# The last sequence's closing heads written out in an order of their own

## The chip, the cores and the metric

One NeuronCore of a Trainium2 chip runs the whole program. The metric is the device time of one execution in microseconds (us), the median of three runs. PE is the matrix engine (TensorE), DVE the VectorE, ACT the ScalarE, POOL the GpSimd engine, SP the engine that issues most DMAs.

## The reference

Eight sequences of 256 tokens, width 256. Layer norm, causal attention with 16 heads of 128 and rotary positions, a residual; then layer norm again, a router that picks 2 of 8 experts for each token, the experts' gated products (width 176), a shared expert of width 352, and a residual:

```python
x = x + _L0_attn_ref(_layernorm(x, axis=-1), L0_attn_wq, L0_attn_wk, L0_attn_wv, L0_attn_wo)
x = x + _L0_ffn_ref(_layernorm(x, axis=-1), L0_ffn_gate_w, L0_ffn_w1, L0_ffn_w3, L0_ffn_w2, L0_ffn_sw1, L0_ffn_sw3, L0_ffn_sw2)
# within the second: topk_w, topk_idx = jax.lax.top_k(scores, K); topk_w = topk_w / jnp.sum(topk_w, ...)
# y_all = einsum(silu(x @ w1[e]) * (x @ w3[e]), w2[e]);  shared = silu(x @ sw1) * (x @ sw3) @ sw2
# return (y + shared).reshape(hidden_states.shape)
```

## The kernel before, in words

Every fp32 product is made of three products of halves ("hi" and "lo"): ACT copies a PSUM result to the hi half, DVE subtracts it from PSUM for the lo half, PE multiplies (helper `three`, L652). The order of the work on each engine is written out by hand, and semaphores tie the engines together.

The attention runs over sequences b = 0 to 7 and heads h = 0 to 15 (`sequence` on each engine). One head on PE is: `transpose_probs(h)` (three transposes of the normalised probabilities, L692), `scores(h+2)` (L685 and L652), `project(h+4)`, half of a value product, `attend(h)` (L652 and L701), `output(h-1)`. Around it DVE does `probs_lo`, `invert`, `mask_and_max`, the two rotary products (L1020, L1027) and `att_lo`; POOL does the rotary sum (`rope_sum`, L480) and the lo half `low` (L1642); ACT does the hi copies, `normalise` and `exps`. Heads 12 to 15 of the last sequence have no projection of a next head, so PE has less to do in them.

While sequence b runs, the router of sequence b-1 is worked off in its heads: PE `turn_rows` in head 4 (four transposes, L793), `gate_scores` in head 5, `ranks` in head 10; DVE `compare`, `rows_rank`, `places`, `reduce_both` in heads 6, 8, 10, 11; POOL `address` in head 12 and four indirect DMAs (`send`, L1761) that scatter the token rows to the lists of the experts. The router's PSUM tiles share banks 3 and 4 with the scores, so PE waits for `max_done` of the head whose scores stood there.

In the closing heads of the last sequence two things are filled in. The shared expert's first products for row tiles 0 to 2: `up_s(t, u)`, six products of 352 columns (u = 0 the gate, u = 1 the other factor), which need the hi half (`rows_high`, ACT) and the lo half (`rows_low`, DVE, L1193) of the tile; then `silu_s` (ACT, L1518), `mult_s` (DVE, L1199), `turn_s` (three transposes on PE, L846), `high_s`, `low_s` (L1205), `down_s` (nine products) and `add_s`. All `up_s` use banks 0 and 1 in turn, so `up_s(1, 0)` waits for `silu_s(0)` and `up_s(1, 1)` for `mult_s(0)`:

```python
elif t == S1:
    pe.wait_ge(acts_e_done, NJ - 1)
else:
    pe.wait_ge(sil_s_done, t)
```

And the first list of expert tiles (`plan_tiles(0, part)`, small DVE steps that wait for each other). SP loads expert weights that overwrite attention weights from head 11 on (L570, L606), and a tile's rows (`tile_in`, L583) once the list is done and all sends of sequences 0 to 6 have landed.

Then comes a loop over 39 expert tiles j (NF = 21 in the first list, 18 in the late one): PE `turn_x(j+1)`, `up_e(j)`, `turn_e(j-1)`, `down_e(j-2)`. `turn_x(j)` waits for `low_x(j-1)` on DVE (L1217), because its PSUM tile is single. The last sequence's own residual and router are worked off inside it, at the tiles that TURN, GATE and RANK name; the late list follows at j = RANK+2 to RANK+8, and tile 21 is the first that needs it. The remaining shared-expert tiles and the sums come last.

## Time and profile before

| | us |
|---|---|
| median of 3 runs (lowest, highest) | 745.26 (744.4, 746.28) |
| the profiled execution's own time | 743.42 |
| its span | 741.6 |
| PE, DVE, ACT, POOL busy in it | 716.5, 629.1, 535.0, 513.0 |

Times in views count from the start of the span. A line of a timeline gives start, duration, engine, source line, operation, tiles, and in brackets the idle time before it with what ended it. Matmuls are pipelined: the time one takes on PE is read from the start of the next, not from its duration.

### The profile page before, as it was taken

Reading aid. Unit: us, or ns where it says so; the run is one execution under the profiler, and the core shown is the slowest. Engines: PE = TensorE matmul, PEld = TensorE weight load, DVE = VectorE, ACT = ScalarE, POOL = GpSimd, SP = SyncE. Lnnn points to the kernel's source line nnn. Section 1 sums busy time; section 2 is a strip of 40 time slices with the busy share of each in tenths; the row PEclk is TensorE's granted clock in tenths of the full one; section 3 lists DMA queues with packets and bytes.
Section 4 is the critical chain, followed back from the end, with each engine's and each line's share of the span. In section 5 each row is a group of like instructions: output and inputs, shape, how many; then the busy total and the mean of one; then the engine's idle time right before and its main releaser. Section 6 shows DMA issues by size and latency. Waiting matters only on the chain.

```text
span 741.6 us, 16481 instructions
## 1 busy us (share of the span) xinstructions
PE 716.5 (97%) x5481; PEld 686.0 (93%) x5481; DVE 629.1 (85%) x1787; ACT 535.0 (72%) x1683; POOL 513.0 (69%) x536
## 2 busy tenths in 40 slices
PE   4899999999999999999999999999999989999998
PEld 4787999999999999999999999999999979999997
DVE  5898889998998889889989988989898956866567
ACT  5788777777777777777777777777677755666564
POOL 5878667777777777877787778777866724544554
PEclk9999999999999999999999999999999999999999
DMA  6554202331323133213321321130454364344392
GB/s 209 141 170 142 95 25 94 124 132 35 107 107 117 44 111 111 104 45 126 110 93 41 137 104 60 37 106 30 142 194 176 138 214 134 120 130 132 104 310 82
DMA packets 49484, 85.92 MB, mean 116 GB/s; under 512 B 8440, under 2 KB 40152, under 8 KB 47800
## 3 DMA queue, kind: packets, MB, share of 16 engines
q1 hardware_dynamic: 45352, 73.44, 29.8%
q0 software_dynamic: 4048, 11.42, 4.3%
q8 instruction: 45, 0.74, 0.4%
q14 instruction: 39, 0.32, 0.1%
HBM read 60.12 MB, written 44.59 MB: 141 GB/s over the span
## 4 chain that ended last, share of the span: by engine, by line
PE 83%; DVE 8%; ACT 4%; POOL 2%; issue 2%; DMA 1%; SPq 0%; ACTq 0%; POOLq 0%; DVEq 0%
PE bank L652 64%; PE bank L692 5%; PE bank L685 3%; PE bank L701 3%; DVE work L1027 2%; PE bank L890 1%; PE bank L871 1%; DVE work L1020 1%; ACT work L1437 1%; PE bank L800 1%; POOL work L480 1%; DVE w_lo L994 1%; PE bank L846 1%; ACT w_hi L1420 1%; PE bank L907 1%
## 5 line engine op out<-in xcount | busy, mean ns | idle before, releaser
L1642 POOL TENSOR_TENSOR qkt_lo<-work,qkt_hi 128x512 fp32r<-128x512 f32 x128 | 166.0, 1297 | 84.3 <-ACT qkt_hi L1430 84.3
L480 POOL TENSOR_TENSOR work<-work 128x512 f32<-128x512 f32 x127 | 165.2, 1301 | 47.3 <-DVE work L1027 44.2
L1027 DVE TENSOR_TENSOR work<-bank,sinn 64x512 f32<-64x512 f32 x256 | 176.1, 688 | 3.4
L1430 ACT CAST qkt_hi<-work 128x512 fp32r<-128x512 f32 x128 | 79.6, 622 | 96.3 <-POOL work L480 94.4
L652 PE MATMUL bank<-xnt_hi,w_lo 128*128 128x256 f32 x512 | 146.3, 286 | 2.1 <-DVE xnt_lo L1058 2.1
L652 PE MATMUL bank<-xnt_lo,w_hi 128*128 128x256 f32 x512 | 145.8, 285 | 0.0
L652 PE MATMUL bank<-xnt_hi,w_hi 128*128 128x256 f32 x512 | 145.8, 285 | 0.0
L1437 ACT ACTIVATE work<-work,bias 128x128 f32<-128x128 f32 (+1 forms) x256 | 112.7, 441 | 0.0
L1020 DVE TENSOR_TENSOR work<-bank,cosn 128x512 f32<-128x512 f32 x128 | 88.1, 688 | 18.9 <-PE bank L652 18.5
L652 PEld LDWEIGHTS bank<-xnt_hi,w_lo 128*128 128x128 f32 x512 | 98.8, 193 | 2.9 <-DVE xnt_lo L1058 2.9
L652 PEld LDWEIGHTS bank<-xnt_hi,w_hi 128*128 128x128 f32 x512 | 99.1, 194 | 0.0
L652 PEld LDWEIGHTS bank<-xnt_lo,w_hi 128*128 128x128 f32 x512 | 99.1, 193 | 0.0
L652 PE MATMUL bank<-w_hi,att_lo 128*128 128x256 f32 x256 | 82.8, 323 | 0.0
L652 PE MATMUL bank<-w_hi,xnt_hi 128*128 128x512 f32 (+1 forms) x256 | 81.5, 359 | 0.0
L1036 DVE CUSTOM_DVE_ANT_0 work<-bank,mask 128x128 f32<-128x128 f32 (+1 forms) x256 | 78.7, 345 | 1.1 <-PE bank L652 1.1
L652 PE MATMUL bank<-w_hi,xnt_lo 128*128 128x512 f32 (+1 forms) x192 | 72.1, 376 | 3.2 <-ACT work L1518 2.0
L652 PE MATMUL bank<-w_lo,att_hi 128*128 128x256 f32 x256 | 72.3, 282 | 0.0
L652 PE MATMUL bank<-w_hi,att_hi 128*128 128x256 f32 x256 | 72.0, 281 | 0.0
L1053 DVE TENSOR_TENSOR att_lo<-bank,att_hi 128x256 fp32r<-128x256 f32 x128 | 54.1, 422 | 19.6 <-ACT att_hi L1470 17.0
L1048 DVE TENSOR_TENSOR pt_lo<-bank,pt_hi 128x256 fp32r<-128x256 f32 x128 | 53.4, 417 | 13.8 <-ACT pt_hi L1455 12.8
L692 PE MATMUL bank<-ident,work 128*128 128x128 f32 x384 | 63.1, 273 | 0.7 <-ACT work L1443 0.6
L1443 ACT ACTIVATE work<-work,rinv 128x256 f32<-128x256 f32 x128 | 63.3, 495 | 0.0
(191 smaller groups left out, 2124.3 us busy)
## 6 DMA issues: line engine op xcount, KB each, us to landing
rows_by_expert<-in_zero_t SPq DMA_DIRECT2D x17, 1028.0 KB
weights_split<-stage SPq DMA_DIRECT2D x40, 176.0 KB, 1.9
w_lo<-weights_split SPq DMA_DIRECT2D x4, 1408.0 KB, 10.3
w_lo<-results_by_token SPq DMA_DIRECT2D x16, 256.0 KB, 5.1
w_lo<-rows_by_expert SPq DMA_DIRECT2D x24, 128.5 KB, 2.2
w_hi<-weights_split SPq DMA_DIRECT2D x2, 1536.0 KB, 6.7
stage<-in_L_ffn_w SPq DMA_DIRECT2D x32, 88.0 KB, 2.2
weights_split<-stage SPq DMA_DIRECT2D x20, 128.0 KB, 1.9
```

Source lines behind the costliest of these rows:

```text
L480: eng.tensor_tensor(roped[:, a], rope_cos[:, a], rope_sin[:, a], ALU.add).then_inc(rope_add, 1)
L652: mm = pe.matmul(out, lhs[a], rhs[b], start=start and n == 0, stop=stop and n == 2, skip_group_check=more)
L692: mm = pe.transpose(p_t[:, k, :], prob[h % 2][:, k * P:(k + 1) * P], ident[:, :])
L1020: nc.vector.tensor_tensor(rope_cos[:, a], p_qk[a][:, :, :], c, ALU.mult)
L1027: op = nc.vector.tensor_tensor(rope_sin[lo:lo + 64, a], p_qk[a][hi:hi + 64, :, :], sn, ALU.mult)
L1036: nc.vector.tensor_tensor_reduce(prob[a][:, cols], p_s[a][:, t, keys], mask[:, m], -SCALE, BIG, ALU.add, ALU.min, bias[:, a, t:t + 1]).the ...
L1048: nc.vector.tensor_tensor(pts[1][:, :, :], p_t[:, 0:2, :], pts[0][:, :, :], ALU.subtract).then_inc(pt_lo, 1)
L1053: nc.vector.tensor_tensor(att[a][1][:, :], p_o[:, a, :], att[a][0][:, :], ALU.subtract).then_inc(o_lo, 1)
L1430: nc.scalar.copy(qkt[a][0][:, :, :], roped[:, a]).then_inc(qkt_hi, 1)
L1437: nc.scalar.activation(prob[a][:, c], prob[a][:, c], ACT.Exp, bias=bias[:, a, t:t + 1], scale=-1.0, accum_out=rsum[:, a, t:t + 1]).then_in ...
L1443: nc.scalar.activation(prob[a][:, P:3 * P], prob[a][:, P:3 * P], ACT.Copy, scale=rinv[:, a, 1:2]).then_inc(prob_done, 1)
L1642: nc.gpsimd.tensor_tensor(qkt[a][1][:, :, :], roped[:, a], qkt[a][0][:, :, :], ALU.subtract).then_inc(qkt_lo, 1)
```

## The change

- PE's `sequence` of the last b ends after head 11, and a `closing` of its own follows. In it `up_s(0,0)` stands between the scores and the attend of head 12, `up_s(0,1)` behind the transposes of head 13, both of tile 1 behind those of head 14, `up_s(2,0)` behind those of head 15, `up_s(2,1)` ahead of the last output. `turn_s` and `down_s` of all three tiles move behind the last output; the first expert product `up_e(0)` stands among them.
- The three tiles' first products get banks of their own: (0, 1), (2, 3), (4, 5). They wait for the attention to be done with these banks, no longer for `silu_s` and `mult_s`.
- ACT does `silu_s(0)` and its table load only behind the hi copy of head 15's probabilities; before, in head 13.
- The first list's steps stand in other gaps on DVE, after `mask_and_max` and ahead of `att_lo`.
- In the last sequence the router of sequence 6 runs one head earlier (`soon`), with the banks swapped. The first two sends are issued in head 11, the last two in head 12.
- The rotary sum of head 15 goes from POOL to DVE.
- The last sequence's residual and router start later inside the tile loop: TURN, GATE, RANK from 1, 2, 7 to 3, 4, 9; `residual`, `rows_stats`, `rows_mv` stand at j = 0 ahead of `low_x(2)`, `rows_norm` at j = 2. The late list moves to j = 11 to 17. POOL's order of `results_out` and the last sends is shifted by two tiles.

```diff
-TURN, GATE, RANK = 1, 2, 7
+TURN, GATE, RANK = 3, 4, 9
...
-        p_turn = [cut(3, P), cut(7, P)]
+        p_turn = [cut(a, P) for a in (3, 4, 7)]
...
-        p_us = [bank[0], bank[1]]
+        def p_us(t, u):
+            return bank[((0, 1), (2, 3), (4, 5))[t][u] if t < S1 else 1 - u]
...
-                for h in range(N):
+                soon = int(b is LAST)
+                for h in range(12 if b is LAST else N):
...
-                    if b is not FIRST and h in (4, 5):
+                    if b is not FIRST and h + soon in (4, 5):
                         pe.wait_ge(max_done[1], j0 + h + 3)
...
+                probs(12)
+                pe.wait_ge(qkt_lo, j0 + 15)
+                scores(14)
+                up_s(0, 0)
+                pe.wait_ge(v_lo, B * G)
+                pe.wait_ge(v_hi, B * 2 * G)
+                attended(12)
+                finished(11)
+                probs(13)
+                up_s(0, 1)
+                pe.wait_ge(qkt_lo, j0 + 16)
+                scores(15)
+                attended(13)
+                finished(12)
+                probs(14)
+                up_s(1, 0)
+                up_s(1, 1)
+                attended(14)
+                finished(13)
+                probs(15)
+                up_s(2, 0)
+                attended(15)
+                finished(14)
+                up_s(2, 1)
+                finished(15)
...
+                    elif t == 1:
+                        pe.wait_ge(v_hi, B * 2 * G)
+                    elif t == 2:
+                        pe.wait_ge(max_done[1], B * N)
...
-            up_s(2, 1)
-            down_s(0)
+            closing()
             pe.wait_ge(first_plan_done, 2)
...
             turn_x(0)
+            turn_s(0)
+            turn_s(1)
+            pe.wait_ge(experts_in, 16 * (2 * G - 1))
+            up_e(0, e[0])
+            down_s(0)
             turn_s(2)
             down_s(1)
...
+                    if h == 11 and b is LAST:
+                        dve.wait_ge(rope_mul, B * N)
+                        dve.wait_ge(rope_add, B * N - 1)
+                        rope_sum(nc.vector, N - 1)
...
+                probs_then_inverse(14)
+                plan_tiles(0, 4)
+                plan_tiles(0, 5)
+                plan_tiles(0, 6)
+                attended(14)
+                probs_then_inverse(15)
+                nc.vector.memset(acts_e[:, :, I:], 0.0)
+                mult_s(0)
+                attended(15)
+                mult_s(1)
...
-                mult_e(j)
-                if 0 <= j < 2:
+                if j == 0:
+                    residual(LAST)
+                    rows_stats(B, LAST)
+                    rows_mv(B)
+                else:
+                    mult_e(j)
+                if j < 2:
                     add_s(j + 1)
...
+                probs_high(15)
+                silu_s(0)
+                attended(15)
+                silu_s(1)
...
+                        if b is LAST and h == 11:
+                            send(xn2[:, 1, :], 0, 1)
+                        if b is LAST and h == 12:
+                            second_place(b)
+                            pool.wait_ge(own_done, 3 * b - 1)
+                            send(xn2[:, 0, :], 1, 0)
+                            send(xn2[:, 1, :], 1, 1)
...
-                pool.wait_ge(ye_cp, 8 + n)
+                pool.wait_ge(ye_cp, 10 + n)
```

PE, head 14 of the last sequence, from the products behind its transposes to the first product of `attend(14)` (L652 with 352 columns is `up_s`, L846 `turn_s`); before:

```order
L652 MATMUL bank<-w_hi,xnt_lo 128x352 [waits sil_s_done,xs_lo]
L652 MATMUL bank<-w_hi,xnt_hi 128x352 x2
L652 MATMUL bank<-w_hi,xnt_lo 128x352
L652 MATMUL bank<-w_hi,xnt_hi 128x352 x2
L846 MATMUL bank<-ident,work 128x128 [waits v_hi,acts_s_done]
L846 MATMUL bank<-ident,work 128x128
L846 MATMUL bank<-ident,work 96x128
L652 MATMUL bank<-w_hi,xnt_lo 128x352 [waits acts_s_done]
L652 MATMUL bank<-w_hi,xnt_hi 128x352 x2
L652 MATMUL bank<-w_hi,xnt_lo 128x352
L652 MATMUL bank<-w_hi,xnt_hi 128x352 x2
L652 MATMUL bank<-pt_hi,v_lo 128x256 [waits pt_lo]
```

and now (L653 is the helper):

```order
L653 MATMUL bank<-w_hi,xnt_lo 128x352 [waits v_hi,xs_lo]
L653 MATMUL bank<-w_hi,xnt_hi 128x352 x2
L653 MATMUL bank<-w_hi,xnt_lo 128x352
L653 MATMUL bank<-w_hi,xnt_hi 128x352 x2
L653 MATMUL bank<-w_hi,xnt_lo 128x352 [waits max1]
L653 MATMUL bank<-w_hi,xnt_hi 128x352 x2
L653 MATMUL bank<-w_hi,xnt_lo 128x352
L653 MATMUL bank<-w_hi,xnt_hi 128x352 x2
L653 MATMUL bank<-pt_hi,v_lo 128x256 [waits pt_lo]
```

The transposes of `turn_s(0)` are gone from here, and the products of tile 1 wait for the value tile and the row maxima in place of the silu and the product of tile 0.

POOL, heads 11 and 12 of the last sequence (L480 and L481 are `rope_sum`, L1742 and L1859 `address`, L1642 and L1749 `low`, L1761 and L1878 `send`); before, from the rotary sum of head 15 on:

```order
L480 TENSOR_TENSOR work<-work 128x512 [waits s_ps,rope_mul]
L1742 CAST slot<-red 128x4 [waits cleared,red_done]
L1743 TENSOR_TENSOR gaps<-red 128x2
L1642 TENSOR_TENSOR qkt_lo<-work,qkt_hi 128x512 [waits qkt_hi]
L1761 DMA rows_by_expert<-xn,slot 18432x257 [waits routed,own_done]
L1761 DMA rows_by_expert<-xn,slot 18432x257
L1753 TENSOR_SCALAR xn<-own 128x2 [waits scattered]
L1761 DMA rows_by_expert<-xn,slot 18432x257 [waits own_done]
```

and now, from the rotary sum of head 14 on:

```order
L481 TENSOR_TENSOR work<-work 128x512 [waits s_ps,rope_mul]
L1859 CAST slot<-red 128x4 [waits cleared,red_done]
L1860 TENSOR_TENSOR gaps<-red 128x2
L1749 TENSOR_TENSOR qkt_lo<-work,qkt_hi 128x512 [waits qkt_hi]
L1878 DMA rows_by_expert<-xn,slot 18432x257 [waits routed,own_done]
L1878 DMA rows_by_expert<-xn,slot 18432x257
L1749 TENSOR_TENSOR qkt_lo<-work,qkt_hi 128x512 [waits qkt_hi]
L1870 TENSOR_SCALAR xn<-own 128x2 [waits scattered]
L1878 DMA rows_by_expert<-xn,slot 18432x257 [waits own_done]
```

Two sends now stand ahead of the lo half of head 15, where before that lo half stood ahead of the first send; the rotary sum of head 15 is gone.

DVE, the start of the tile loop (L1217 and L1288 are `low_x`, L1213 and L1284 `add_s`, L1222 and L1293 `mult_e`, L1136 and L1208 `residual`); before:

```order
L1213 TENSOR_TENSOR resid<-resid,bank 128x256 [waits ys_ps]
L1217 TENSOR_TENSOR qkt_lo<-bank,qkt_hi 128x256 [waits xe_hi]
L1153 TENSOR_SCALAR xn<-resid,mv,rstd 128x256 [waits rstd2_done]
L1153 TENSOR_SCALAR xn<-resid,mv,rstd 128x256
L1205 TENSOR_TENSOR v_lo<-bank,v_hi 128x256 [waits as_hi]
L1205 TENSOR_TENSOR v_lo<-bank,v_hi 96x128
L1217 TENSOR_TENSOR qkt_lo<-bank,qkt_hi 128x256 [waits xe_hi]
L1222 TENSOR_TENSOR work<-work,bank 128x176 [waits sil_e_done]
L1213 TENSOR_TENSOR resid<-resid,bank 128x256 [waits ys_ps]
L1217 TENSOR_TENSOR qkt_lo<-bank,qkt_hi 128x256 [waits xe_hi]
```

and now:

```order
L1288 TENSOR_TENSOR qkt_lo<-bank,qkt_hi 128x256 [waits xe_hi]
L1208 TENSOR_TENSOR resid<-resid,bank 128x512 [waits y_ps]
L1213 BN_STATS stats<-resid 128x6 [waits resid_done]
L1213 BN_STATS stats<-resid 128x6
L1219 BN_AGGR mv<-stats 128x2 [waits stats2_done]
L1219 BN_AGGR mv<-stats 128x2
L1284 TENSOR_TENSOR resid<-resid,bank 128x256 [waits ys_ps]
L1288 TENSOR_TENSOR qkt_lo<-bank,qkt_hi 128x256 [waits xe_hi]
L1293 TENSOR_TENSOR work<-work,bank 128x176 [waits sil_e_done]
```

The last sequence's residual and its statistics now stand between `low_x(1)` and `low_x(2)`; before, they were done ahead of this piece, and only the normalisation (L1153) stands in it.

## Rows read from the trace of the kernel before

**Rows 1.** Part 1 of the page: busy time of the engines.

```profile
PE 716.5 (97%) x5481; PEld 686.0 (93%) x5481; DVE 629.1 (85%) x1787; ACT 535.0 (72%) x1683; POOL 513.0 (69%) x536
```

**Rows 2.** PE's waits from 580 us on: engine, line, what it waited for, total, times, longest.

```profile
PE bank L652 <- ACT work L1518: 2.0, 1, 2.0
PE bank L652 <- DVE xnt_lo L1193: 1.1, 2, 0.9
PE bank L652 <- DVE pt_lo L1048: 0.9, 1, 0.9
PE bank L846 <- DVE work L1199: 0.5, 1, 0.5
```

**Rows 3.** Timeline of PE in head 3 of the last sequence.

```profile
551.59 0.39 PE L652 MATMUL bank<-pt_hi,v_lo 128*128 128x256 f32 x1
```

**Rows 4.** Timeline of DVE there.

```profile
552.07 0.08 DVE L1036 DVE_READ_ACCUMULATOR2_ANT bias<- 128x1 f32 x1
```

**Rows 5.** Timeline of PE, closing heads 12 to 15.

```profile
589.44 0.49 PE L692 MATMUL bank<-ident,work 128*128 128x128 f32 x3
589.76 0.39 PE L685 MATMUL bank<-work 128*128 128x128 f32 x2
...
594.36 0.39 PE L685 MATMUL bank<-work 128*128 128x128 f32 x2
...
594.94 0.33 PE L652 MATMUL bank<-w_hi,xnt_lo 128*128 128x352 f32 x1
...
601.92 0.49 PE L846 MATMUL bank<-ident,work 128*128 128x128 f32 x3
602.16 0.41 PE L652 MATMUL bank<-w_hi,xnt_lo 128*128 128x352 f32 x1
...
603.21 0.28 PE L652 MATMUL bank<-pt_hi,v_lo 128*128 128x256 f32 x1
...
603.71 0.37 PE L652 MATMUL bank<-w_hi,att_lo 128*128 128x256 f32 x1
...
604.51 0.49 PE L692 MATMUL bank<-ident,work 128*128 128x128 f32 x3
```

**Rows 6.** Timeline of PE, `down_s(2)` and the transposes of tile 2.

```profile
615.25 0.28 PE L652 MATMUL bank<-w_hi,v_lo 128*128 128x256 f32 x1
...
616.33 0.38 PE L871 MATMUL bank<-ident,stage 128*128 128x128 f32 x2
```

**Rows 7.** Groups of DVE's instructions in the first 60 us: the one rotary sum there.

```profile
L480 DVE TENSOR_TENSOR work<-work 128x512 f32<-128x512 f32 x1 | 0.7, 691 | 0.0
```

**Rows 8.** Timelines of DVE and POOL at head 12: `rows_low(0)` and the rotary sum of head 15.

```profile
590.24 1.14 DVE L1193 TENSOR_TENSOR xnt_lo<-stage,xnt_hi 128x256 fp32r<-128x256 f32 x1
...
589.83 1.27 POOL L480 TENSOR_TENSOR work<-work 128x512 f32<-128x512 f32 x1 [1.36 <-DVE work L1027]
```

**Rows 9.** Timeline of ACT, from the hi copy of head 13 to `silu_s(0)`.

```profile
598.61 0.35 ACT L1470 CAST att_hi<-bank 128x256 fp32r<-128x256 f32 x1
...
600.27 0.46 ACT L1518 ACTIVATE work<-bank 128x352 f32<-128x352 f32 x1
```

**Rows 10.** Timelines of POOL and SP: second send, the step behind its landing, first tile load.

```profile
594.67 0.97 POOL L1761 DMA_INDIRECT rows_by_expert<-xn,slot  x1 [0.30 <-issue]
602.12 0.19 POOL L1753 TENSOR_SCALAR xn<-own 128x2 int32<-128x2 f32 x1 [6.48 <-DMA rows_by_expert<-xn,slot]
...
607.46 1.39 SPq L583 DMA_DIRECT2D stage<-rows_by_expert  x2
```

**Rows 11.** DMA issues from 585 to 660 us: KB each, median us from issue to landing.

```profile
stage<-rows_by_expert SPq DMA_DIRECT2D x10, 128.5 KB, 2.3
...
rows_by_expert<-xn,slot POOLq DMA_INDIRECT x6, 2.7
```

**Rows 12.** Timeline of DVE: the last residual, and what follows its statistics.

```profile
609.28 0.69 DVE L1136 TENSOR_TENSOR resid<-resid,bank 128x512 f32<-128x512 f32 x1 [1.07 <-PE bank L652]
...
610.95 0.58 DVE L1205 TENSOR_TENSOR v_lo<-bank,v_hi 128x256 fp32r<-128x256 f32 x2
```

More of the change, by code:

```diff
@@ L1355, in _ @@
                 sequence(b)
-            residual(LAST)
-            rows_stats(B, LAST)
-            rows_mv(B)
+            closing()
+            low_x(0)
+            low_s(0)
+            mult_s(2)
             low_s(1)
-            mult_s(2)
-            nc.vector.memset(acts_e[:, :, I:], 0.0)
+            mult_e(0)
             add_s(0)
-            low_x(0)
-            rows_norm(B, LAST)
             low_s(2)
@@ L1382, in _ @@
                 if j == RANK:
[L1383 removed]
+                    places(B, 2)
                 if j == RANK + 1:
@@ L1646, in sequence @@
                 j0 = b * N
-                for h in range(N):
-                    if b is not LAST or h + 3 < N:
+                soon = int(b is LAST)
+                for h in range(13 if b is LAST else N):
+                    if b is not LAST or h + 3 < N - 1:
                         pool.wait_ge(rope_mul, j0 + h + 4)
```

266 lines of the change are left out of this document (151 added, 115 removed).

## The prediction

> **What bounds the kernel now.** I read the page first, then the waits of PE, then PE's timeline in the closing heads, then the other engines where PE waits. PE is busy 97% of the span [rows 1], so time can only go where PE stands still or does needless work; no product is added or removed here. From 580 us on, PE waits in a handful of places and all lie in the closing heads and behind them [rows 2]: 2.0 for the first silu of the shared expert, 0.9 for the lo half of the first tile (of 1.1 in two waits), 0.9 for the lo half of head 13's probabilities, 0.5 for the product of tile 2. The reader should see that the heads have little PE work of their own here, so the chain from probabilities over ACT and DVE back to PE shows, and that the shared expert's products, which could cover it, themselves wait for ACT and DVE because they share two banks. I take the stretch from the transposes of head 12 (589.44 [rows 5]) to the end of `down_s(2)` (616.33 [rows 6]): 26.9 us.
>
> **The work in that stretch** is the same after the change, as the same instructions stand in it. By contiguous rows [rows 5, 6]: three transposes of probabilities 0.32 (589.44 to 589.76), scores 0.58 (594.36 to 594.94), `turn_s` 0.24, one `up_s` 1.05, one attend 0.50, one output 0.80 (601.92, 602.16, 603.21, 603.71, 604.51), `down_s` 1.08 (615.25 to 616.33). `turn_x`, two transposes, I take as two thirds of `turn_s`, 0.16; `up_e` has the products of `up_s`, 1.05. Counts: 4 x 0.32 + 2 x 0.58 + 6 x 1.05 + 4 x 0.50 + 5 x 0.80 + 3 x 0.24 + 3 x 1.08 + 2 x 0.16 + 1.05 = 20.1. So 6.8 of the 26.9 are waits and restarts.
>
> **The waits after the change,** walked through in the new order, each engine's queue by itself:
> - `up_s(0,0)` still waits for `rows_low(0)`: 0.9. The rotary sum of head 15 now stands ahead of it on DVE, 0.69 by the one such sum in the trace [rows 7]; but `rows_low(0)` took 1.14 before, stretched until POOL's rotary sum was over (589.83 + 1.27 [rows 8]), and that sum is gone. Its 256 columns cost about 0.4, so the two changes cancel.
> - Head 13's attend: `up_s(0,1)` and the scores, 1.05 + 0.58, stand ahead of it, more than the 0.9 wait. Gone. The wait for the silu (2.0) goes as tile 1 has banks 2 and 3; ACT's silu with its table load comes behind the last hi copy, while PE still has `up_s(2,0)`, attend, output, `up_s(2,1)` ahead of the last output. That is 1.05 + 0.50 + 0.80 + 1.05 = 3.4 from the start of `up_s(2,0)`, and the lo half of head 15's attend is ready about 0.15 before PE asks.
> - Head 15's attend waits for its lo half, covered by only one `up_s`: 0.2 (between nothing and the 0.9 of head 13 before; nearest to the former).
> - `up_e(0)` waits for the hi and lo half of tile 0. Two `turn_s` (0.48) cover a chain of transposes, ACT copy, DVE subtraction of about 1.2: 0.7.
> - `down_s(2)` is covered by `down_s(1)` and `turn_x(1)`, 1.24, for a chain of about 1.5: 0.25.
>
> Sum 2.05. The new stretch is 20.1 + 2.05 = 22.15, **4.75 shorter.**
>
> **What the change gives back.**
> - Head 3 of the last sequence, **0.6**. The router's transposes stood in head 4 and now stand in head 3, right before the attend, which started at 551.59 [rows 3]. They may start only when `mask_and_max` of head 5 is done, which on DVE in this head was at 552.07 + 0.08 = 552.15 [rows 4], late because the normalisation of head 2 stands ahead of it. 552.2 - 551.6 = 0.6, and PE is bound in these heads, so nothing later absorbs it. Zero would need DVE earlier; nothing ahead of it changes.
> - Start of the tile loop, **0.8.** `turn_x(3)` needs `low_x(2)`, and on DVE the residual with its statistics, 610.95 - 609.28 = 1.67 [rows 12], `add_s(1)` and `low_x(2)` itself, about 0.4 each by half of the 0.69, now lie between `low_x(1)` and it: 2.45. `low_x(1)` ends about 1.1 behind PE's `turn_x(1)`; so 3.55 on that side. PE has 0.25 + 1.08 + 0.16 + 1.05 + 0.16 = 2.7. Before, the residual was done while PE had `down_s(0)` to do. Bounds: 0 if DVE's queue is early, 1.67 for the whole block; 0.8 by the sum.
> - `turn_rows` at tile 3, **0.15** (behind `rows_norm`, which now follows two lo halves), and tile 21, **0.1**: the late list is done at j = 17, not 15, which leaves about 3.2 us to its first use, for one SP step and a load of 2.3 [rows 11]; between nothing and a tile's 2.0 (0.16 + 1.05 + 0.16 and a `down_e` like an attend).
> - The tile list's steps on DVE, the order of sends and results on POOL in the loop, and the other router steps cost nothing: they keep their distance to what needs them, and cover by PE's products is as before. If it went, each would show as a wait of PE in the loop, of which there is none now [rows 2].
>
> Together 1.65, so **3.1 saved.** The profiled execution took 743.42 for a span of 741.6: 740.3. The median before is 1.84 higher, 745.26; from it, **742.2.**
>
> **The first tile's rows** (`x_got(0)`) are the one transfer that comes close, and I cost it at nothing. PE wants them some 15.8 us behind head 12's transposes (the 22.15 less the blocks from `turn_x(0)` on). POOL's lo half of head 14 ended 1.36 before 589.83 [rows 8], so the first two sends start about 0.8 before and 0.5 behind those transposes. In the clear a send lands in 2.7 [rows 11]; next to the weight loads the second send landed 6.48 behind the end of its issue, 0.97 + 6.48 = 7.45 [rows 10]. From the step behind that landing to the first tile load 5.34 passed (602.12 to 607.46 [rows 10]), with two sends in the clear. The first pair now runs ahead of the weights: step at +3.4. The second pair runs among them: 3.4 + 5.34 + (7.45 - 2.7) = 13.5, and 2.3 to land: 15.8. No wait, with nothing to spare.
>
> **Rivals.**
> 1. *Both pairs of sends are held by the weight loads.* Then the step is at 0.5 + 7.45 = +8.0, the load at 8.0 + 5.34 + 4.75 = 18.1, the rows at 20.4: PE stands 4.6 before `turn_x(0)`, and everything behind waits too. 4.6 - 3.1 = 1.5 slower, **746.8.** It decides from rows later than +18.9. For: both sends of the same pair were slow before. Against: the second send is issued about as long before the weights move as a send in the clear takes. 0.08.
> 2. *The table load costs more than it shows.* Between ACT's copy (ending at 598.96) and the silu (600.27) lie 1.31 [rows 9]. If the switch took as long once more, 1.31, in its new place, the lo half of head 15's attend, ready 0.15 ahead, would be 1.2 late: 1.9 saved, **743.4.** Against: in the rows nothing is left between copy and silu that the load does not fill. 0.05. The Trainium skill (ScalarE: Activation LUTs, What ACT_TABLE_LOAD costs) states about 1.28 us for the load and about 1.38 more for a drain, at every change of set; by it this is the result, and the row here shows only the load.
> 3. *DVE's rotary sum waits for POOL's second send.* It would end about 1.2 later, with `rows_low(0)` and `up_s(0,0)`: **743.4.** For: the stretched `rows_low(0)` [rows 8]. Against: there POOL did a sum, not a send. 0.05. The Trainium skill (SBUF — State Buffer, the shared port of VectorE and GpSimd) says that a VectorE instruction with two inputs in SBUF is blocked for the whole of a GpSimd instruction that reads SBUF. By that rule the 1.14 is explained, the trace agrees, and it would hold here if a send counts as one.
> 4. *The late list slips by a tile:* 2.0 lost at tile 21, **744.2.** 0.07.
> 5. *The two new waits (0.6, 0.8) and the 0.15 do not come,* because DVE is earlier than I count: **740.6.** 0.13.
>
> **How the numbers follow.** My forecast, 2.3 to 4.0 saved, has 0.62. About 0.3%, 2.2 us, is what a measurement of this kernel can tell from no change. Faster by more: 0.58 of the forecast (its lower edge falls short) and rival 5: 0.71. Within: the rest of the forecast, rivals 2 to 4, half of rival 1: 0.25. Slower: the other half of rival 1, 0.04. The range reaches from a little below rival 5 to a little above rival 4, with the 0.8 by which medians differ: 740.0 to 744.8. Rival 1 and the far tails are left out.
>
> **What would show it.** Right: in the closing heads no wait of PE for the silu; waits of about 0.9 before `up_s(0,0)`, 0.7 before `up_e(0)`, 0.8 for `low_x(2)` before tile 3, and a new one of 0.6 in head 3, ended by the row maxima; `down_s(2)` ending about 4.1 earlier than 616.33. Wrong: a wait of PE for the rows of tile 0 (rival 1), one for the lo half of head 15's attend (rival 2), one above 1.5 before `up_s(0,0)` (rival 3), one at tile 21 (rival 4), or none in head 3.

## The result, and the profile after

The changed kernel takes 742.68 us (median of 7 runs, 742.07 to 744.08) against 745.39 for the kernel before in the same runs (7 runs, 744.35 to 746.28): ratio 0.9966, 95% interval 0.9955 to 0.9978. That is 2.7 us less, between 1.7 and 3.4. The profiled execution of the changed kernel took 742.33 for a span of 740.4. It was 0.45 us later than the profiled execution of before already ahead of the first changed place, so I compare stretches, not absolute times.

Part 1 of the page after; DVE has one instruction more and POOL one fewer, the rotary sum of head 15:

```profile
PE 716.4 (97%) x5481; PEld 686.1 (93%) x5481; DVE 628.8 (85%) x1788; ACT 535.8 (72%) x1683; POOL 511.4 (69%) x535
```

PE's waits from 530 to 742 us (engine, line, what it waited for, total, times, longest):

```profile
PE bank L908 <- DMA stage<-rows_by_expert: 1.0, 1, 1.0
PE bank L653 <- DVE xnt_lo L1265: 0.7, 1, 0.7
PE bank L823 <- DVE bias L1077: 0.5, 1, 0.5
PE bank L908 <- DVE qkt_lo L1288: 0.5, 1, 0.5
PE bank L653 <- DVE v_lo L1276: 0.4, 1, 0.4
PE bank L653 <- issue: 0.4, 1, 0.4
PE bank L823 <- DVE xn L1225: 0.2, 1, 0.2
```

Against [rows 2], the waits for the silu (2.0), for head 13's lo half (0.9) and for the product of tile 2 (0.5) are gone. In order, the rows above are: the rows of tile 0; the lo half of the shared expert's first tile; the row maxima in head 3; `low_x(2)` ahead of `turn_x(3)`; an old one near the end of the program; `up_e(0)`; the router's transposes at tile 3. The first was not forecast.

Timelines of PE, ACT, POOL, SP and DVE in the same execution (start, duration, engine, line, operation, tiles, idle time before it and what ended it):

```profile
552.64 0.66 PE L823 MATMUL bank<-ident,xn 128*128 128x128 f32 x4 [0.54 <-DVE bias L1077]
...
590.44 0.49 PE L693 MATMUL bank<-ident,work 128*128 128x128 f32 x3
...
592.20 0.43 PE L653 MATMUL bank<-w_hi,xnt_lo 128*128 128x352 f32 x1 [0.69 <-DVE xnt_lo L1265]
...
602.86 0.38 PE L653 MATMUL bank<-pt_hi,v_lo 128*128 128x256 f32 x1
...
607.10 0.44 PE L908 MATMUL bank<-ident,stage 128*128 128x128 f32 x2 [1.01 <-DMA stage<-rows_by_expert]
607.38 0.82 PE L883 MATMUL bank<-ident,work 128*128 128x128 f32 x6
608.61 0.42 PE L653 MATMUL bank<-w_lo,qkt_lo 128*128 x1 [0.41 <-issue]
...
612.51 0.39 PE L653 MATMUL bank<-w_hi,v_lo 128*128 128x256 f32 x1
...
613.68 0.38 PE L908 MATMUL bank<-ident,stage 128*128 128x128 f32 x2
...
615.76 0.44 PE L908 MATMUL bank<-ident,stage 128*128 128x128 f32 x2 [0.52 <-DVE qkt_lo L1288]
...
602.37 1.28 ACT L1619 ACT_TABLE_LOAD   x1
603.66 0.47 ACT L1619 ACTIVATE work<-bank 128x352 f32<-128x352 f32 x1
...
589.99 1.06 POOL L1878 DMA_INDIRECT rows_by_expert<-xn,slot  x1 [0.17 <-issue]
591.36 0.97 POOL L1878 DMA_INDIRECT rows_by_expert<-xn,slot  x1 [0.30 <-issue]
...
597.59 0.19 POOL L1870 TENSOR_SCALAR xn<-own 128x2 int32<-128x2 f32 x1 [3.92 <-DMA rows_by_expert<-xn,slot]
...
599.49 0.97 POOL L1878 DMA_INDIRECT rows_by_expert<-xn,slot  x1 [0.30 <-issue]
...
605.00 3.44 SPq L584 DMA_DIRECT2D stage<-rows_by_expert  x4
...
590.79 0.69 DVE L481 TENSOR_TENSOR work<-work 128x512 f32<-128x512 f32 x1
...
591.73 0.41 DVE L1265 TENSOR_TENSOR xnt_lo<-stage,xnt_hi 128x256 fp32r<-128x256 f32 x1
...
613.31 0.68 DVE L1208 TENSOR_TENSOR resid<-resid,bank 128x512 f32<-128x512 f32 x1
...
615.28 0.42 DVE L1288 TENSOR_TENSOR qkt_lo<-bank,qkt_hi 128x256 fp32r<-128x256 f32 x1
```

The stretch of the prediction, from the transposes of head 12 (590.44) to the end of `down_s(2)` (613.68), is now 23.24 us, 3.65 less than the 26.89 of [rows 5, 6]; 4.75 was forecast. What is missing is the 1.01 before `turn_x(0)`. Read the chain behind it backwards: SP loads the rows at 605.00, as the last send has landed; POOL could issue the last two sends only behind 597.59, as the first pair had landed 3.92 after POOL ran out of other work. In front of the stretch head 3 cost 0.55. Behind it the distance to before shrinks from 2.65 at `turn_x(2)` to 1.45 from tile 6 on (1.9 at tiles 9 and 10, as the router's ranks now stand two tiles later): 1.2 lost at the start of the tile loop. So these two executions show 3.65 - 0.55 - 1.2 = 1.9 saved; the medians say 2.7. (The later start takes 0.45 of this, and 0.25 goes behind PE's last product; that leaves the 1.2 by which the spans differ.)

### The profile page after: what moved, and what is told of

Read it like the earlier page. It is cut to its first block, busy times and chain, and to the rows that moved or that the text cites. A ratio compares the mean times of both kernels' runs of the same rounds, so it can differ in the third digit from the quotient of the medians.

```text
span 740.4 us, 16481 instructions
## 1 busy us (share of the span) xinstructions
PE 716.4 (97%) x5481; PEld 686.1 (93%) x5481; DVE 628.8 (85%) x1788; ACT 535.8 (72%) x1683; POOL 511.4 (69%) x535
## 4 chain that ended last, share of the span: by engine, by line
PE 72%; DVE 11%; POOL 6%; ACT 4%; DMA 3%; issue 3%; SPq 0%; POOLq 0%; DVEq 0%; ACTq 0%
PE bank L653 55%; PE bank L693 4%; DVE work L1068 4%; PE bank L686 3%; POOL work L481 3%; PE bank L702 3%; DMA rows_by_expert<-xn,slot 2%; POOL qkt_lo L1749 2%; DVE work L1061 2%; PE bank L908 1%; PE bank L927 1%; DVE work L1077 1%; PE bank L830 1%; ACT work L1513 1%; DVE w_lo L1035 1%
## 5 line engine op out<-in xcount | busy, mean ns | idle before, releaser
L1749 POOL TENSOR_TENSOR qkt_lo<-work,qkt_hi 128x512 fp32r<-128x512 f32 x128 | 166.0, 1297 | 83.4 <-ACT qkt_hi L1506 83.2
L481 POOL TENSOR_TENSOR work<-work 128x512 f32<-128x512 f32 x126 | 164.0, 1302 | 46.8 <-DVE work L1068 44.0
L653 PE MATMUL bank<-xnt_hi,w_lo 128*128 128x256 f32 x512 | 146.2, 286 | 2.2 <-DVE xnt_lo L1099 2.2
L653 PE MATMUL bank<-xnt_hi,w_hi 128*128 128x256 f32 x512 | 145.7, 284 | 0.0
L653 PE MATMUL bank<-xnt_lo,w_hi 128*128 128x256 f32 x512 | 145.6, 284 | 0.0
L653 PEld LDWEIGHTS bank<-xnt_hi,w_lo 128*128 128x128 f32 x512 | 98.7, 193 | 3.1 <-DVE xnt_lo L1099 3.0
L653 PEld LDWEIGHTS bank<-xnt_hi,w_hi 128*128 128x128 f32 x512 | 99.1, 194 | 0.0
L653 PEld LDWEIGHTS bank<-xnt_lo,w_hi 128*128 128x128 f32 x512 | 99.0, 193 | 0.0
L653 PE MATMUL bank<-w_hi,att_lo 128*128 128x256 f32 x256 | 82.6, 323 | 0.0
L653 PE MATMUL bank<-w_hi,xnt_hi 128*128 128x512 f32 (+1 forms) x256 | 81.5, 359 | 0.0
L653 PE MATMUL bank<-w_hi,xnt_lo 128*128 128x512 f32 (+1 forms) x192 | 72.0, 375 | 0.7 <-DVE xnt_lo L1265 0.7
L653 PE MATMUL bank<-w_lo,att_hi 128*128 128x256 f32 x256 | 72.2, 282 | 0.0
L653 PE MATMUL bank<-w_hi,att_hi 128*128 128x256 f32 x256 | 71.9, 281 | 0.0
```

The costliest lines, as they stand in the source:

```text
L481: eng.tensor_tensor(roped[:, a], rope_cos[:, a], rope_sin[:, a], ALU.add).then_inc(rope_add, 1)
L653: mm = pe.matmul(out, lhs[a], rhs[b], start=start and n == 0, stop=stop and n == 2, skip_group_check=more)
L1749: nc.gpsimd.tensor_tensor(qkt[a][1][:, :, :], roped[:, a], qkt[a][0][:, :, :], ALU.subtract).then_inc(qkt_lo, 1)
```

## The experiments

Theory: the closing heads gain because tiles have banks of their own and products stand where waits were; what came out short is the transfer of tile 0's rows; the two places given back, head 3 and `turn_x(3)`, are DVE being late. All edits are to the changed kernel, and "later" or "earlier" is counted from the transposes of head 12 of each execution.

### Banks or order?

`e2_two_banks` keeps the order and takes the banks back:

```diff
-            return bank[((0, 1), (2, 3), (4, 5))[t][u] if t < S1 else 1 - u]
+            return bank[u if t < S1 else 1 - u]
...
                 attended(13)
+                silu_s(0)
                 rows_high(2)
...
                 attended(14)
+                silu_s(1)
                 probs_high(15)
-                silu_s(0)
                 attended(15)
-                silu_s(1)
```

> Starting from the changed kernel, the new order stays but the first products of the shared expert's tiles share banks 0 and 1 again, and silu and product of tiles 0 and 1 stand in heads 13 and 14 on ACT and DVE, as before the change. Theory A (most of the gain is the banks: without them tile 1 waits for silu and product of tile 0): PE waits about 2.1 us for ACT's silu before up_s(1,0) (the copy of head 13 and the table load end near 600.2, PE asks near 598.05) and about 0.5 for the product before up_s(1,1); the wait of 1.0 for the first tile's rows goes, as PE comes later; net 1.6 slower than the changed kernel, about 744.3. Rival B (the gain is the order alone: the products as cover and the turning of the tiles moved behind the last output): no silu wait above 0.5, 742.7.

Measured 744.83 (10 runs), ratio to the kernel before 1.0 (0.9988 to 1.0012). PE's waits:

```profile
PE bank L653 <- ACT work L1613: 2.8, 2, 1.9
...
PE bank L902 <- DMA stage<-rows_by_expert: 0.5, 1, 0.5
```

The waits for the silu are back, 1.9 before `up_s(1,0)` and 0.85 before `up_e(0)`, which here waits for the silu of tile 2. With them the whole gain is gone by the medians, 2.15 (five of the ten executions also had less clock, see the paragraph on the size below). In the traces the stretch is 25.30 (589.88 to 615.18), 2.06 longer than in the changed kernel: the order alone still takes 1.6 off the 26.9 of before, about what the change gives back in head 3 and in the tile loop, and the banks take off the other 2.06. (Silu and product of two tiles moved as well, as the shared banks force them to.) The wait for tile 0's rows shrank only to 0.5, though PE asked 2.1 later: the rows came 1.6 later too.

### What holds the rows of tile 0?

Three edits of the sends, and two of the loads beside them. `e3_second_buffer` gives the last two sends a copy of the rows, so that they need not wait for the first two; `e4_router_not_early` puts the router, and so the sends, one head later; `e8_pool_sum` puts the rotary sum back on POOL, ahead of the sends; `e5_weights_held` holds the last weight loads until the sends have landed; `e6_small_pieces` cuts these loads.

```diff
# e3_second_buffer
+                        nc.scalar.copy(second[:, :, 0:D], xn2[:, :, 0:D]).then_inc(second_done, 1)
...
-                            second_place(b)
+                            pool.wait_ge(second_done, 1)
+                            nc.gpsimd.tensor_scalar(second[:, :, D].bitcast(I32), own[:, :], 1.0, 1.0, ALU.add,
+                                                    ALU.mult).then_inc(own_done, 1)
...
-                            send(xn2[:, 0, :], 1, 0)
-                            send(xn2[:, 1, :], 1, 1)
+                            send(second[:, 0, :], 1, 0)
+                            send(second[:, 1, :], 1, 1)
# e4_router_not_early
-                soon = int(b is LAST)
+                soon = 0
...
# e8_pool_sum: off DVE, and on POOL ahead of the first send
-                        rope_sum(nc.vector, N - 1)
...
+                            if b is LAST:
+                                pool.wait_ge(rope_mul, B * N)
+                                rope_sum(nc.gpsimd, N - 1)
# e5_weights_held, SP ahead of the last group's loads
+                    sp.wait_ge(scattered, 64 * SEQS)
# e6_small_pieces, for the two large loads (step = 512)
...
+                for at in range(lo, hi, step):
+                    to = min(at + step, hi)
+                    sp.dma_start(whl[a][:, at:to].bitcast(F32), w_d[a, :, at:to]).then_inc(done, 16)
```

> Starting from the changed kernel, the last two sends for sequence 6 read a copy of the rows of their own (ACT makes it in head 8, 512 columns), so that they no longer wait for the landing of the first two. Theory A (the 1.0 us before turn_x(0), by which the closing stretch came out longer than forecast, is the second pair of sends, started late behind the landing of the first pair): send 3 starts near 593.9 instead of 598.06, all have landed by 602.5 even at 6 us each, tile 0 is there before PE asks, the wait is gone, and the stretch from the transposes of head 12 to the end of down_s(2) is 22.2 instead of 23.24; 741.7. Rival B (the weight loads hold all of these transfers, whenever they start): the sends land at the same time as now, near 604.3, and the wait stays at 1.0; 742.7. Rival C (the copy on ACT delays head 8): PE waits 0.3 or more in heads 8 and 9, which eats part of the gain.

> Starting from the changed kernel, the router of sequence 6 runs again in the heads in which it ran before (transposes in head 4, sends behind the lo half of head 15). Theory A (the one head earlier buys time for the rows of tile 0, at the price of the 0.5 in head 3): the wait in head 3 is gone, the first send starts 3 to 4 us later, and by the distances of the kernel before the rows of tile 0 land about 19.6 us behind the transposes of head 12, near 609.5: PE waits about 4 us before turn_x(0); net 2.4 slower than the changed kernel, 745.1, so that nothing is left of the gain. Rival B (later sends run after the weight loads and land in 2.7 us, so the rows come hardly later): wait of 1.0 to 1.5 and 0.5 gained in head 3: 742.2 to 742.7.

> Starting from the changed kernel, the rotary sum of head 15 goes back from DVE to POOL, ahead of the first send. Theory A (its place on DVE frees POOL for the sends, and on DVE it costs what the stretched lo half of tile 0 did): POOL's first send starts 1.3 us later, the wait before turn_x(0) grows from 1.0 to 2.0 or 2.3, and the wait before up_s(0,0) stays within 0.3 of 0.7, as rows_low(0) takes about 1.1 instead of 0.41 again; about 743.9. Rival B (the sum on DVE delays rows_low(0), and the sends end with the weight loads whenever they start): wait before up_s(0,0) near zero, wait for the rows as now, 742.0.

> Starting from the changed kernel, SP issues the last group of weight loads (3.1 MB) only when all sends for sequence 6 have landed. Theory A (the sends are slow because they run among these loads): without them a send lands in about 2.7 us, the step behind the first pair comes near 594.7 instead of 597.59, all sends have landed near 599.7, the rows of tile 0 near 602.5, and the wait before turn_x(0) is gone; the weights then arrive 8 to 9 us later than now, near 608, about when up_e(0) asks for them, so the time stays between 741.7 and 743.5. Rival B (the sends are slow for a reason of their own, as the scatter to many rows or POOL's descriptors): step still near 597.6, sends landing in 5 us and more; the wait for the rows stays, that for the weights comes on top: 744 or more.

> Starting from the changed kernel, the two large loads of the last group (8 and 11 KB in one packet for each partition) are cut into 10 loads of 512 columns (2 KB a packet). Theory A (the queues take turns packet by packet, so that a send's packets of 1 KB wait behind large ones): the sends land in 3 to 4 us instead of 5 to 6, the step behind the first pair comes 2 us earlier, near 595.6 against 597.59, the wait before turn_x(0) is gone, 741.7. Rival B (the DMA engines' bytes are shared evenly or the engines are simply full, whatever the size): landings and the wait as now, 742.7, or a little more for the ten issues on SP.

`e3_second_buffer`: 742.08 (5 runs), ratio to before 0.9962 (0.9948 to 0.9976). No wait before `turn_x(0)`, and the stretch is 22.25 (591.03 to 613.28), where 22.15 had been forecast without that wait. No wait shows in heads 8 and 9. POOL and SP in it:

```profile
594.94 0.99 POOL L1887 DMA_INDIRECT rows_by_expert<-stage,slot  x1 [0.28 <-POOL stage L1805]
...
604.16 2.82 SPq L586 DMA_DIRECT2D stage<-rows_by_expert  x4
```

The sends started 3.7 earlier (594.94 against 598.06, less the 0.59 by which this execution is later), but the rows were loaded only 1.4 earlier (604.16 against 605.00). Both theories had a part: starting earlier helps, but beside the loads the sends then take longer to land (the last one 6.9 in `e10_three`, which has the same sends, against 4.74 in the changed kernel).

`e4_router_not_early`: 745.97 (10 runs), ratio 1.0016 (1.0007 to 1.0026). Head 3's wait is gone, the rows came at 609.39 where 609.5 was expected. But the time is 3.3 above the changed kernel, not 2.4. PE's timeline, then the windows of the same execution (window, time, then busy time and instructions of PE, PEld, DVE, ACT, POOL, then the granted clock, DMA share, GB/s):

```profile
609.39 0.69 PE L909 MATMUL bank<-ident,stage 128*128 128x128 f32 x2 [3.59 <-DMA stage<-rows_by_expert]
609.87 1.49 PE L884 MATMUL bank<-ident,work 128*128 128x128 f32 x6
```

```profile
604.00:608.00 4.00, 1.80 (x13) 1.59 (x12) 1.13 (x3) 0.45 (x2) 0.52 (x2) 0.99 0.13 39
...
610.00:612.00 2.00, 2.00 (x10) 1.78 (x9) 1.11 (x4) 1.62 (x6) 0.00 (x0) 0.50 0.67 174
...
614.00:616.00 2.00, 2.00 (x16) 2.00 (x16) 0.45 (x2) 0.53 (x2) 0.00 (x0) 0.81 0.70 193
```

While PE stood these 3.6 us its granted clock fell to half (0.50, the 1.2 GHz level), near 608, and it came back near 614.8, 5.4 us after PE had resumed. The six transposes of the turned tiles took 1.49 instead of 0.82, and from `turn_x(0)` to `turn_x(1)` 6.90 passed instead of 5.05 (609.39 to 616.29, 607.10 to 612.15). So in this execution that wait cost 3.6 and 1.85 more. Without the one head by which the router runs earlier, nothing is left of the gain.

`e8_pool_sum`: 747.92 (one run). I had expected 743.9.

```profile
PE bank L908 <- DMA stage<-rows_by_expert: 3.6, 1, 3.6
PE bank L653 <- DVE xnt_lo L1261: 0.9, 1, 0.9
```

```profile
591.40 1.28 POOL L481 TENSOR_TENSOR work<-work 128x512 f32<-128x512 f32 x1 [1.02 <-DVE work L1068]
592.84 1.06 POOL L1877 DMA_INDIRECT rows_by_expert<-xn,slot  x1 [0.17 <-issue]
...
603.35 0.19 POOL L1869 TENSOR_SCALAR xn<-own 128x2 int32<-128x2 f32 x1 [6.85 <-DMA rows_by_expert<-xn,slot]
...
591.70 1.25 DVE L1261 TENSOR_TENSOR xnt_lo<-stage,xnt_hi 128x256 fp32r<-128x256 f32 x1
```

Theory A holds on DVE: `rows_low(0)` is stretched again, to 1.25, until 0.27 behind the end of POOL's sum (592.95, 592.68), and the wait before `up_s(0,0)` is 0.9, within the 0.3 of 0.7. But the sum waits 1.02 for its product on POOL, the first send starts 2.3 later, falls in the middle of the weight loads, and the step behind the first pair comes 5.2 later. The lo half of head 15 is late as well, and the long wait halves PE's clock again. Undoing this one move costs 5 us in this execution, more than the whole gain, and nearly all of it through the sends that stand behind the sum on POOL: 2.6 of longer wait and 1.9 through the clock.

`e5_weights_held`: 747.15 (one run). POOL and SP:

```profile
595.54 0.19 POOL L1871 TENSOR_SCALAR xn<-own 128x2 int32<-128x2 f32 x1 [1.14 <-DMA rows_by_expert<-xn,slot]
...
597.30 0.97 POOL L1879 DMA_INDIRECT rows_by_expert<-xn,slot  x1 [0.30 <-issue]
...
599.99 0.32 SPq L571 DMA_DIRECT2D w_hi<-weights_split  x1
...
603.77 2.84 SPq L584 DMA_DIRECT2D stage<-rows_by_expert  x4
```

That settles what slows the sends. Without the loads beside them the step comes 2.8 earlier (595.54 less 0.75, against 597.59), and the last send has landed within 2.7 of its start (597.30 to 599.99), where it took 4.74 in the changed kernel. DVE and POOL did the same work at that time as in the changed kernel, so it is not the issuing that was slow. My time was wrong: the loads of the tiles' rows now stood behind 3.1 MB of weights in SP's queue, and PE waited 4.1 for them.

`e6_small_pieces`: 742.86 (8 runs), ratio 0.9971 (0.996 to 0.9982), no change against the changed kernel.

```profile
PE bank L911 <- DMA stage<-rows_by_expert: 0.7, 1, 0.7
```

```profile
596.58 0.19 POOL L1873 TENSOR_SCALAR xn<-own 128x2 int32<-128x2 f32 x1 [2.63 <-DMA rows_by_expert<-xn,slot]
...
605.03 2.83 SPq L587 DMA_DIRECT2D stage<-rows_by_expert  x4
```

The first pair lands 1.3 earlier with the small packets, but the tile load comes only 0.25 earlier. (The Trainium skill, DMA: Bandwidth & Descriptors, "Queues, rings and completion order", states that a DMA engine takes turns between queues packet by packet; the earlier landing of the first pair agrees with it.) For the last send the gain is gone: it landed 5.92 behind its start, where it took 4.74 in the changed kernel.

### Head 3

`e1_head3` puts the router's transposes behind the output of head 2:

```diff
-                        if h + soon == 4:
-                            turn_rows(b, soon)
...
                         output((h - 1) % N)
+                    if b is LAST and h == 3:
+                        pe.wait_ge(max_done[1], j0 + h + 3)
+                        turn_rows(b, soon)
```

> Starting from the changed kernel, the four router transposes of head 3 of the last sequence move behind the output product of head 2, so that attend(3) and that output lie between them and the wait for the row maxima of head 5. Theory A (the 0.5 us that PE stands in head 3 is the wait for the maxima and nothing later absorbs it): the wait of 0.5 for the bias tile in head 3 is gone, no wait takes its place, and head 12 of the last sequence starts 0.5 us earlier against head 3; 0.5 us less in all, about 742.2. Rival (the transposes pass the lateness on: the gate products of head 4 now wait for ACT's copy of them): a wait of 0.3 to 0.5 appears in head 4 and head 12 starts as late as now, 742.7.

743.18 (one run). The wait in head 3 is gone, and head 12 came 0.55 earlier against the heads before it, as theory A has it. Behind that the execution lost as much again, in a place that neither theory named:

```profile
PE bank L911 <- DMA stage<-rows_by_expert: 1.6, 1, 1.6
```

In this execution the first pair landed 0.45 later, and PE stood 1.6 before `turn_x(0)` instead of 1.0. That is not the edit's doing as far as the traces show: the first send starts 0.45 ahead of head 12's transposes here as in the changed kernel, so the sends had come forward with the heads. With the same sends beside the same loads this wait was 1.0, 1.6, 1.4 and 1.3 in the executions of the changed kernel and of `e1_head3`, `e7_stats_later` and `e9_residual_early`, and the last two leave head 3 as it was. So one execution at 743.18 cannot say what the edit is worth; `e10_three` does.

### The start of the tile loop

`e7_stats_later` moves the statistics of the last residual one tile on, and the router and the late list with them; `e9_residual_early` puts residual and statistics into gaps of DVE ahead of the loop:

```diff
# e7_stats_later
-TURN, GATE, RANK = 3, 4, 9
+TURN, GATE, RANK = 4, 5, 10
...
+                if j == 1:
+                    rows_stats(B, LAST)
+                    rows_mv(B)
# e9_residual_early
             closing()
+            residual(LAST)
             low_x(0)
             low_s(0)
             mult_s(2)
             low_s(1)
+            rows_stats(B, LAST)
             mult_e(0)
             add_s(0)
+            rows_mv(B)
             low_s(2)
...
-                if j == 0:
-                    residual(LAST)
-                    rows_stats(B, LAST)
-                    rows_mv(B)
```

> Starting from the changed kernel, the last residual stays ahead of low_x(2) on DVE, but its statistics (1.0 us) move to the end of j = 1, and the normalisation, the router, the late list and POOL's order go one tile later (TURN, GATE, RANK 4, 5, 10). Theory A (turn_x(3) waits because residual and statistics stand ahead of low_x(2)): the wait of 0.5 before turn_x(3) is gone, none comes before the router's transposes, and the list is still done in time for tile 21: 742.2. Rival B (the late list slips): the wait is gone but one of 0.5 to 2 stands at tile 21, 742.7 to 744.2. Rival C (DVE is behind anyway, whatever stands there): a wait as long before turn_x(3) or turn_x(4), 742.7.

> Starting from the changed kernel, DVE does the last residual ahead of low_x(0), its statistics ahead of mult_e(0) and the means ahead of low_s(2), where it stands idle (1.4 us ahead of low_x(0) in the run with the second buffer), while PE has the turned tiles and down_s to do. Theory A (residual and statistics, 1.7 us, cost PE time only where they stand between low_x(1) and low_x(2), as before the change they stood in such gaps): the wait of 0.5 before turn_x(3) is gone, no other wait grows, 0.7 less (the step by which tile 3 came nearer in the run with the later statistics), 742.0. Rival B (the residual waits for the last output and holds low_x(0)): the wait before up_e(0) grows from 0.4 to 1.0 and more, and nothing is gained, 742.7. Rival C (DVE has no room anywhere there, as the run with the later statistics only moved the wait to tile 4): a wait of 0.4 or more before one of the tiles 1 to 4, 742.7.

`e7_stats_later`: 745.78 (10 runs), ratio 1.0016 (1.0006 to 1.0027). Theory A fails; both rivals are there:

```profile
PE bank L908 <- DMA w_lo<-rows_by_expert: 1.3, 1, 1.3
...
PE bank L908 <- DVE qkt_lo L1288: 0.4, 1, 0.4
```

`turn_x(3)` came 0.7 nearer, but now `turn_x(4)` waits 0.4, and at tile 21 PE waits 1.3 for its rows and is 1.9 later in all. The late list has no tile to spare.

`e9_residual_early`: 742.11 (6 runs), ratio 0.9958 (0.9944 to 0.9972). No wait before any of tiles 1 to 4 nor before the router's transposes. From `turn_x(2)` to `turn_x(3)` 1.39 pass (613.89 to 615.28) instead of 2.08, 0.7 less, and it stays. In the same execution the rows of tile 0 came 0.2 later. From `turn_x(2)` to tile 6 it still takes 9.16 (613.89 to 623.05), against 8.68 before the change. By their times alone neither this run nor `e3_second_buffer` can be told from the changed kernel, as the intervals of the ratios overlap; what they show, their traces show.

### Three edits together, and two more

`e10_three` is `e1_head3`, `e3_second_buffer` and `e9_residual_early` in one. `e11_further` also loads the last 0.7 MB of the shared expert's weights behind the first two tile loads, and turns tile 0 ahead of the last output (with the residual behind `low_x(0)`):

```diff
+            for j in range(2):
+                tile_in(j)
             for b in range(2):
                 part_in(b, ends[b], ends[b] + (SB - 1) * D, downs_in)
...
-            for j in range(NEAR):
+            for j in range(2, NEAR):
                 tile_in(j)
...
-                finished(15)
...
+            pe.wait_ge(o_lo, LAST * N + N)
             turn_x(0)
+            output(N - 1)
```

> Starting from the changed kernel, three edits together: the router's transposes of head 3 behind the output of head 2, the second buffer for the last two sends, the residual and its statistics in DVE's gaps. Theory A (three separate costs: 0.55 in head 3, up to 1.0 for the rows of tile 0, 0.7 before turn_x(3), and the first is only worth something once the rows no longer hold PE): they add up, 2.0 to 2.25 less than the changed kernel, 740.4 to 740.7, and PE waits neither in head 3 nor before turn_x(0) nor before turn_x(3). Rival B (the rows of tile 0 still bound the closing heads, as the sends end with the weight loads: in the run with the second buffer they came some 0.5 us ahead of PE): with PE 0.55 earlier a wait of 0.3 to 0.6 is back before turn_x(0) in some executions, 741.0 to 741.4.

> As the kernel with the three edits, and in addition the shared expert's last weights (0.7 MB) are loaded behind the first two tile loads instead of ahead of them, and turn_x(0) stands ahead of the last output (residual on DVE behind low_x(0)). Theory A (the sends end with the loads that run beside them, so fewer bytes let the rows of tile 0 come earlier, and the copy and lo half of tile 0 are then covered by the last output): rows of tile 0 1 us earlier or more, no wait before turn_x(0), none before up_e(0), 0.4 to 0.6 less than with the three edits, 739.9 to 740.2. Rival B (the weights for down_s come too late, or turn_x(0) is asked for before the rows are there): a wait of 0.5 to 2 before down_s(0) or turn_x(0), 740.8 to 742.

`e10_three`: 740.36 (5 runs, 740.28 to 741.02), ratio to before 0.9935 (0.992 to 0.995), 2.3 less than the changed kernel's median. PE's waits:

```profile
PE bank L655 <- DVE xnt_lo L1270: 0.7, 1, 0.7
PE bank L655 <- DVE v_lo L1281: 0.4, 1, 0.4
PE bank L655 <- issue: 0.4, 1, 0.4
PE bank L913 <- DMA stage<-rows_by_expert: 0.3, 1, 0.3
```

The three savings add up, as theory A has it: 0.57 in head 3, 0.67 before `turn_x(0)`, 0.69 before `turn_x(3)`, together 1.93; the profiled executions lie 1.91 apart. In this execution 0.3 of rival B's wait for the rows is there, and 0.4 is lost again near tile 26; the cause of that was not tried.

`e11_further`: 741.91 (5 runs), ratio 0.9951 (0.9936 to 0.9966), slower than `e10_three` by 1.5. Rival B:

```profile
609.06 0.36 PE L657 MATMUL bank<-w_hi,v_lo 128*128 128x256 f32 x1 [1.43 <-DMA w_lo<-weights_split]
```

Tile 0 was indeed turned 0.96 earlier than in `e10_three`, without a wait, but `down_s(0)` then waited 1.43 for its weights. The gain was passed on to the next transfer in SP's queue. And the reason that theory A gave did not hold: with 0.7 MB fewer beside them (the two large loads stayed) the sends landed no earlier, the last one 12.10 behind the transposes of head 12 (595.05 + 6.90, less 589.85), against 12.13 in `e10_three` (594.74 + 6.91, less 589.52). What was shorter is the load of tile 0's rows behind them, 2.0 from issue to landing in place of 3.0.

## Why the prediction came out as it did

742.2 was forecast, 742.68 measured, inside the range. That it lies so close is luck. The forecast took 3.1 off the profiled execution of before, to 740.3, and the profiled execution of the changed kernel took 742.33, 2.0 more. Then it added 1.84, by which the median of before lay above its profiled execution; for the changed kernel this is 0.35. Two misses of 2.0 and 1.5 in opposite directions leave 0.5. By its steps:

- **The work and the waits of the closing heads** (22.15). Right but for one wait: 22.25 without it (`e3_second_buffer`), 23.24 with it. Singly, counted from the end of the work ahead to the next start, as the 20.1 of work was counted: 0.84 before `up_s(0,0)` (forecast 0.9), 0.28 before head 15's attend at 602.86 (0.2), 0.74 before `up_e(0)` at 608.61 (0.7), 0.22 before `down_s(2)` at 612.51 (0.25), together 2.08 of the forecast 2.05; none for the silu. (The waits listed above are shorter, as a product's listed duration, 0.28 for 256 columns, reaches past the 0.12 behind which the next one starts.) With 1.17 before `turn_x(0)`, counted in the same way, 20.0 of the 23.24 is left for the work. That the banks of their own are what removes the silu wait is shown by `e2_two_banks`.
- **The first tile's rows, "I cost it at nothing". This step failed.** It cost 1.0 in the profiled execution and 1.3 to 1.6 in three others with the same sends. Both halves of its sum were off, in opposite directions. "The first pair now runs ahead of the weights: step at +3.4": it ran among them, and the step came at +7.15. Of the 3.75 between, `e5_weights_held` puts 2.8 down to the weights, and 0.4 is the second send's start, at +0.92 and not at +0.5. From the step to the load I had 10.1; it was 7.41, as the loads ended on the way. In all the load came at +14.56 instead of the +13.5 that the sum implied. It is a mild form of rival 1. The margin was nil by my own count, and then a cost of nothing is the lower edge and not a middle value. With the 0.45 by which this execution was late already, `down_s(2)` ended 2.65 earlier, where about 4.1 was to show that the forecast is right.
- **Head 3, 0.6:** 0.55. Right, and for the reason given. "Nothing later absorbs it" is borne out by `e10_three`, where the 0.57 stays to the end; `e1_head3`, a single execution with a longer wait for the rows of tile 0, leaves it open.
- **Start of the tile loop, 0.8 and 0.15:** waits of 0.52 and 0.18, and 1.2 lost in all from `turn_x(2)` to tile 6. Of this 0.7 is the place of residual and statistics (`e9_residual_early`); the other 0.5 is there in that run too, and was not taken apart.
- **Tile 21, 0.1:** no wait. That its list has less than a tile to spare is shown by `e7_stats_later`.
- **Rival 2, the table load:** refuted. The silu starts at 603.66, directly behind the load (602.37 and 1.28), as before. The Trainium skill (ScalarE: Activation LUTs, What ACT_TABLE_LOAD costs) has 1.28 and about 1.38 more for a drain; here the measurement has the first and not the second, and the measurement decides.
- **Rival 3, the rotary sum held by a send:** refuted. It took 0.69 at 590.79, beside the sends of 589.99 and 591.36. POOL's sum does stretch DVE (`e8_pool_sum`); the sends here did not. The Trainium skill's rule (SBUF — State Buffer, SBUF: two separate sides), by which a GpSimd instruction that reads SBUF blocks a VectorE instruction with two inputs there, agrees with the trace for the sum (`rows_low(0)` took 1.25 beside it and 0.41 in the changed kernel), and these sends do not count as one.
- **Rivals 4 and 5:** the list did not slip, and the new waits did come.

Of the size: the terms as measured give 3.65 - 0.55 - 1.2 = 1.9, the medians 2.7. The granted clock goes with most of the difference. Of the 48 executions of the kernel before that were timed beside the experiments, 28 had a mean granted clock of 0.999 or 1.000 and took 743.78 to 745.67, median 744.45; 20 had 0.995 to 0.998 and took 745.27 to 746.75, median 745.88. All seven of the changed kernel had 1.000. Against the first group it is 1.8 faster, near the 1.9 of the terms; the median of before used above, 745.39, lies among the times of the second. `e2_two_banks`, which has the long wait for the silu again, is divided in the same way: five executions at 0.999 or 1.000 (743.75 to 744.37) and five at 0.998 (745.29 to 746.24). That this wait sometimes costs clock would fit, but it is not shown: the traces kept of these two kernels are of executions at 0.999 and 1.000, so where the clock fell in the others is left open.

## What to carry to other kernels

A reordering that brings independent work in front of a wait pays only if that work is not itself tied to the waiting engine by a shared buffer; look for the bank first and the order second. When PE stops waiting for engines, the next wait is for whichever transfer had the least slack: work out its slack to the end, price "no margin" at more than nothing, and ask what else is in flight when it starts. A move between engines can matter most for what stands behind it in the queue that it leaves (`e8_pool_sum`), and work that costs PE nothing in one gap can cost it a few instructions later: of the 1.7 us of residual and statistics, 0.7 showed on PE (`e9_residual_early`).

## What the runs showed of the chip that I had not expected

- A wait can have a second price. While PE stood 3.6 us its granted clock fell to 0.50, and it stayed there for 5.4 us of the work behind, which cost another 1.85 us (`e4_router_not_early`; the same in `e8_pool_sum`, where `turn_x(0)` to `turn_x(1)` took 6.93 in place of 5.05; 5.83 in `e5_weights_held`, after 4.1). In the profiled executions with waits of 1.0 and 1.9 us (changed kernel, `e2_two_banks`) it stayed at 1.00. My rival 1, priced by the wait of 4.6 alone, was priced too low.
- Indirect sends of 128 KB land 2.7 us behind the start of their issue in the clear (`e5_weights_held`), 4.7 and 6.1 in the changed kernel beside 3.1 MB of loads on another queue, 9.1 in `e8_pool_sum` (594.21 to 603.35). Started 3.7 us earlier, they let the rows be loaded only 1.4 us earlier (`e3_second_buffer`), and with 0.7 MB fewer loads beside them they landed no earlier (`e11_further`).
